# A two-layer cross-attention kernel: the second layer's scores from rows stacked by transfers, and the first layer's stack by way of scratch

### What does this kernel compute?

```python
# B=4, S=1024, F=320; layer 0: 20 heads of 16; layer 1: 8 heads of 40, 60 context rows and 4 more
def L0(x, enc):                          # enc: 64 rows of 192 a batch
    q, k, v = heads(x @ Wq, 20), heads(enc @ Wk, 20), heads(enc @ Wv, 20)
    probs = softmax(q @ k.T / sqrt(16)); probs = probs / probs.sum(-1)
    return merge(probs @ v) @ Wo + bo + x
def L1(x, enc):
    e, ca = enc[:, :60], enc[:, 60:]
    hs = mha(x @ Wq, e @ Wk, e @ Wv)                     # 8 heads
    ca_q1 = einsum('btc,th->bch', ca, Wq_ca)[:, indices]
    ca_hs1 = mha(ca_q1, x, x)
    ca_hs2 = mha(ca_hs1 @ Wq, ca @ Wk_ca, ca @ Wv_ca)
    return (hs + ca_hs2) @ Wout + b_out + x
x = L0(x, ctx_768); x = L1(x, ctx_768)
```

### What does the change do?

The second layer's scores are computed from two stacked operands. KS1 holds the keys of every head in three segments of 40 rows (high, high, low) and a row of ones, and is loaded from scratch once a batch; QS1 holds the queries (high, low, high) and, in row 120, the maxima. A pair of heads is now two matmuls of 121 rows, one for each head, where KS1 has zeros in the columns of the other. QS1 is filled by 16 transfers of one head each from q1H and q1L, two copies of the first segment into the third, and one transfer of the maxima. It shares its memory with the exponentials and the outputs of the second layer.

The first layer's stack no longer goes by 30 transfers: six store q0H and q0L in scratch in HBM, and when these have landed, three load the segments from there. The ScalarE queue issues none of them any more. KB1L, the masked low keys, and its multiplications on GpSimd are gone. The order of the steps is changed in the three sections: in the start section and the loop's first scores steps stand later, with other steps between the maxima and them; in the last section the channel maxima stand ahead of the scores and not between them. In the loop, the scores of the next batch's first half still stand right behind their maxima.

```diff
+SEG1 = [slice(D1 * i, D1 * i + D1) for i in range(3)]
+MAX1 = slice(3 * D1, 3 * D1 + 1)
...
@@ -192,13 +195,13 @@
          ("reciprocals0", 0, 0), ("attend0", 0, 0, 5), ("rec_split0", 0, 0), ("attend0", 0, 0, 6), ("normalize0", 0, 0), ("split_o0", 0, 0), ("hold", 0, 8), ("output0", 0, 0, 0),
          ("output0", 0, 0, 1), ("output0", 0, 0, 2),
          ("split_weights", 2, "W1"), ("tables", 1), ("context_done",), ("load_keys1", 0), ("load1", 0), ("keys1", 0), ("tokens1", 0), ("split1", 0, 0), ("project0", 0, 1, 0), ("project0", 0, 1, 1),
-         ("project0", 0, 1, 2), ("third_rows", 0, 1, 0), ("handover", 0, 0), ("weights_ready",), ("project1", 0, 0, 0), ("maxima0", 0, 1, 0),
-         ("project1", 0, 0, 1), ("third_rows", 0, 1, 1), ("maxima0", 0, 1, 1), ("project1", 0, 0, 2), ("third_rows", 0, 1, 2), ("hold", 0, 5), ("maxima0", 0, 1, 2),
+         ("project0", 0, 1, 2), ("handover", 0, 0), ("weights_ready",), ("project1", 0, 0, 0), ("maxima0", 0, 1, 0),
+         ("project1", 0, 0, 1), ("maxima0", 0, 1, 1), ("project1", 0, 0, 2), ("hold", 0, 5), ("maxima0", 0, 1, 2),
          ("maxima0", 0, 1, 3), ("naturals", 0, 0, 0), ("naturals", 0, 0, 1), ("naturals", 0, 0, 2),
          ("naturals", 0, 0, 3), ("shift0", 0, 1), ("maxima1", 0, 0, 0), ("maxima1", 0, 0, 1), ("maxima1", 0, 0, 2),
-         ("maxima1", 0, 0, 3), ("hold", 0, 5), ("shift1", 0, 0), ("scores1", 0, 0, 0),
-         ("scores1", 0, 0, 1), ("scores1", 0, 0, 2), ("attend0", 0, 1, 0), ("scores1", 0, 0, 3), ("attend0", 0, 1, 1),
-         ("sums1", 0, 0), ("reciprocals1", 0, 0), ("attend0", 0, 1, 2), ("values1", 0, 0), ("attend0", 0, 1, 3),
+         ("maxima1", 0, 0, 3), ("shift1", 0, 0), ("attend0", 0, 1, 0), ("attend0", 0, 1, 1), ("attend0", 0, 1, 2),
+         ("scores1", 0, 0, 0), ("scores1", 0, 0, 1), ("scores1", 0, 0, 2), ("scores1", 0, 0, 3), ("attend0", 0, 1, 3),
+         ("sums1", 0, 0), ("reciprocals1", 0, 0), ("values1", 0, 0),
          ("attend0", 0, 1, 4), ("reciprocals0", 0, 1), ("attend0", 0, 1, 5), ("rec_split0", 0, 1), ("attend0", 0, 1, 6),
          ("normalize0", 0, 1), ("rec_split1", 0, 0), ("split_o0", 0, 1), ("normalize1", 0, 0), ("output0", 0, 1, 0),
...
+          ("maxima0", 1, 0, 0), ("channel_maxima", 0, 2),
+          ("maxima0", 1, 0, 1), ("maxima0", 1, 0, 2), ("scores1", 0, 1, 0), ("channel_maxima", 0, 3), ("scores1", 0, 1, 1),
+          ("scores1", 0, 1, 2), ("scores1", 0, 1, 3),
+          ("sums1", 0, 1), ("reciprocals1", 0, 1), ("rec_split1", 0, 1), ("maxima0", 1, 0, 3),
           ("values1", 0, 1), ("channel_maxima", 0, 4), ("shift0", 1, 0), ("load_keys1", 1), ("normalize1", 0, 1),
...
+        ("channel_maxima", 0), ("shift1", 1), *(("channel_maxima", i) for i in range(1, 6)), ("scores1", 1, 0), ("scores1", 1, 1), ("scores1", 1, 2), ("scores1", 1, 3),
+        ("sums1", 1), ("reciprocals1", 1), ("rec_split1", 1), ("values1", 1), ("channel_maxima", 6),
...
+        KS1 = sb("KS1_sb", [P, H1, 2, NK], F32R)
...
-        PO = sb("PO1", [P, (3 + PAIRS1) * HALF])
-        o1 = PO[:, 0:3 * HALF].rearrange("p (t n) -> p t n", t=3)
-        P1 = PO[:, 3 * HALF:].rearrange("p (t n) -> p t n", t=PAIRS1)
-        rec1 = sb("rec1", [P, P])
-
+
+
+        QS1 = loaded("QS1", "PO1", [P, H1, HALF])
+        PO = home["PO1"][:].rearrange("p n c -> p (n c)")
+        slots = home["PO1"][:].rearrange("p (n two) c -> p two n c", two=2)
+        P1, o1 = slots[:, 0], slots[:, 1, 0:3]
...
                 R0.wait_read(sp, b, "q", s, t)
-                for j, p in enumerate(pairs_of(t)):
-                    r = slice(32 * j, 32 * j + 32)
-                    lo = q0L[r, t] if t < 2 else q0H[64 + 32 * j:96 + 32 * j, t]
-                    for seg, x in zip(SEG, (q0H[r, t], lo, q0H[r, t])):
-                        if isinstance(b, int) and seg is SEG[2]:
-                            continue
-                        sp.dma_start(QS0[seg, p].bitcast(F32), x.bitcast(F32)).then_inc(stack_here, 16)
+                rows = slice(P * t, P * t + FT[t])
+                lo = q0L[:, t] if t < 2 else q0H[FT[2]:P, t]
+                for part, x in enumerate((q0H[0:FT[t], t], lo)):
+                    sp.dma_start(scr["Q0"][part, rows], x.bitcast(F32)).then_inc(stack_out, 16)
+                if t < 2:
+                    return
+
+
+                sp.wait_ge(stack_out, (b * 2 + s) * 96 + 96)
+                for seg, part in zip(SEG, (0, 1, 0)):
+                    sp.dma_start(QS0[seg].bitcast(F32), scr["Q0"][part].rearrange("(p r) c -> r p c", p=PAIRS0))\
+                        .then_inc(stack_here, 16)
...
             def store_context():
                 sp.wait_ge(fill_read, 2 * KEY_FILLS + 1)
+                sp.dma_start(scr["KT"][1, :, 0], kT[1][0][:].bitcast(F32)).then_inc(stored, 16)
                 for part in range(2):
-                    sp.dma_start(scr["KT"][1, :, part], kT[1][part][:].bitcast(F32)).then_inc(stored, 16)
+                    for t in range(3):
+                        sp.dma_start(scr["KH1"][part, TILE1 * t:TILE1 * t + ROWS1[t]],
+                                     kT[1][part][0:ROWS1[t], :, t].bitcast(F32)).then_inc(stored, 16)
...
             def load_keys1(b):
 
-                if not isinstance(b, int):
-                    sp.wait_ge(blocks1_ready, b * 7)
-                sp.dma_start(KT1[:], keys_of(b, 1)).then_inc(keys1_here, 16)
+                if isinstance(b, int):
+                    sp.wait_ge(cleared, 3 + H1)
+                else:
+
+                    R1.wait_full(sp, b - 1, "sT", 1, PAIRS1 - 1)
+                sp.dma_start(KT1[:], keys_of(b, 1)[:, 0]).then_inc(keys1_here, 16)
                 sp.dma_start(TOK[:], scratch("TOK", b)).then_inc(keys1_here, 16)
+                for seg, part in zip(SEG1, (0, 0, 1)):
+                    for i in range(2):
+                        k = scr["KH1"][part, :, bass.ds(b, 1)].rearrange("(p i r) o k -> r i p (o k)", i=2, r=D1)[:, i]
+                        sp.dma_start(KS1[seg, i:H1:2, i].bitcast(F32), k).then_inc(stacked_keys, 16)
...
             def project1(b, s, t):
+
+                R1.wait_read(sp, b, "q", s, t)
+                if t == 2:
+                    project1_channel(b, s)
+                heads = range(HEAD1[t], HEAD1[t] + HEADS1[t])
+                for seg, x, landed in ((SEG1[0], q1H, first1_here[t // 2]), (SEG1[1], q1L, stack1_here)):
+                    for j, h in enumerate(heads):
+                        sp.dma_start(QS1[seg, h].bitcast(F32), x[D1 * j:D1 * j + D1, t].bitcast(F32)).then_inc(landed, 16)
                 if t < 2:
                     return
 
-                R1.wait_read(sp, b, "q", s, 2)
+
+                u = b * 2 + s
+                for landed, h in zip(first1_here, (slice(0, HEAD1[2]), slice(HEAD1[2], H1))):
+                    n = 16 * (h.stop - h.start)
+                    sp.wait_ge(landed, u * n + n)
+                    sp.dma_start(QS1[SEG1[2], h].bitcast(F32), QS1[SEG1[0], h].bitcast(F32)).then_inc(stack1_here, 16)
+
+            def project1_channel(b, s):
                 for seg, src in enumerate((q1H, q1L, q1H)):
                     sp.dma_start(GS[HT * seg:HT * seg + HT, half(s)].bitcast(F32),
                                  src[96:P, 2].bitcast(F32)).then_inc(gs_here, 16)
+
+            def shift1(b, s):
+                R1.wait_read(sp, b, "maxT", s)
+                sp.dma_start(QS1[MAX1].bitcast(F32), nmaxT1[:].bitcast(F32)).then_inc(shift1_here, 16)
...
-                for i, (dst, x, y) in enumerate(key_blocks(KB1H, KT1[:, 0], mKB1, tiles1)
-                                                + key_blocks(KB1L, KT1[:, 1], mKB1, tiles1)):
+                for i, (dst, x, y) in enumerate(key_blocks(KB1H, KT1, mKB1, tiles1)):
...
-            def third_rows(b, s, t):
-
-                act.wait_ge(q0_hi, (b * 2 + s) * 3 + (t + 1))
-                for j, p in enumerate(pairs_of(t)):
-                    act.dma_start(QS0[SEG[2], p].bitcast(F32), q0H[32 * j:32 * j + 32, t].bitcast(F32))\
-                        .then_inc(third_here, 16)
...
+                dve.wait_ge(cleared, 3)
+                for h in range(H1):
+                    nc.vector.memset(KS1[96:P, h, h % 2, 0:K1].bitcast(F32), 1.0).then_inc(cleared, 1)
...
-                    if isinstance(b, int):
-                        pe.wait_ge(stack_here, (s + 1) * 2 * PAIRS0 * 16)
-                        pe.wait_ge(third_here, (s + 1) * PAIRS0 * 16)
-                    else:
-                        pe.wait_ge(stack_here, (u * 3 * PAIRS0 + PAIRS0) * 16)
+                    pe.wait_ge(stack_here, u * 48 + 48)
...
             def scores1(b, s, p):
                 if p == 0:
-                    pe.wait_ge(blocks1_ready, b * 7 + 6)
-                    R1.wait_read(pe, b, "maxT", s)
-                parts = []
-                for i, (t, pair) in enumerate(COMBOS):
-                    if pair == p:
-                        kh = KB1H[:, 2 * i:2 * i + 2].rearrange("p h k -> p (h k)")
```

(68 more changed lines are left out.)

7 lines of the change are left out of this document (1 added, 6 removed), and 3 rows, old and new, of the table STEADY.

### What did one profiled run look like?

The page is one execution under the profiler, slowest core; times in us unless marked ns, Lnnn a source line. Parts: engine busy times, 40 slices in busy tenths (PEclk is TensorE's granted clock), DMA queues, the critical chain, the costliest instruction groups (busy, mean ns, idle before and its releaser), DMA issues.

```text
span 687.0 us, 10851 instructions
## 1 busy us (share of the span) xinstructions
PE 624.0 (91%) x3763; PEld 425.3 (62%) x3763; DVE 360.7 (52%) x658; ACT 294.3 (43%) x587; POOL 96.3 (14%) x79
## 2 busy tenths in 40 slices
PE   6999889998999988998999998998999998989795
PEld 4776665675556656675556665675557665664464
DVE  4656442756762545656752545556763445556403
ACT  2325426433455454443455454533454454523161
POOL 5331600050040020050040020050040010000000
PEclk9789999999999999999999989999999999999998
DMA  8936450025101340124101331015101340000002
GB/s 273 289 99 215 116 137 2 20 47 137 37 3 39 88 144 31 26 48 131 37 2 43 87 122 49 21 46 139 37 2 37 84 122 12 1 12 1 1 1 76
DMA packets 35279, 48.43 MB, mean 70 GB/s; under 512 B 13139, under 2 KB 17667, under 8 KB 35232
## 3 DMA queue, kind: packets, MB, share of 16 engines
q1 hardware_dynamic: 33024, 41.72, 22.0%
q0 software_dynamic: 1248, 4.72, 2.2%
q10 hardware_dynamic: 960, 1.31, 0.7%
HBM read 17.85 MB, written 9.60 MB: 40 GB/s over the span
## 4 chain that ended last, share of the span: by engine, by line
PE 70%; DVE 12%; ACT 6%; issue 6%; DMA 3%; SPq 1%; POOL 1%; ACTq 0%; DVEq 0%; POOLq 0%
PE bank L1210 50%; PE bank L1426 7%; PE bank L1143 3%; PE bank L1294 3%; DVE nmax L973 2%; DVE cmax L1077 2%; DVE nmax L1045 1%; DMA QS<-nmaxT 1%; ACT recH L751 1%; PE bank L1253 1%; PE bank L1341 1%; DMA X_sb<-in_xT 1%; PE bank L1158 1%; ACT PO L803 1%; PE bank L1354 1%
## 5 line engine op out<-in xcount | busy, mean ns | idle before, releaser
L1077 DVE TENSOR_REDUCE cmax<-bank 128x1 f32<-128x512 f32 x96 | 60.6, 680 | 18.8 <-PE bank L1210 18.7
L832 ACT ACTIVATE PO<-bank 128x384 f32<-128x384 f32 x128 | 54.0, 501 | 36.8 <-PE bank L1210 36.4
L743 ACT ACTIVATE loaded_P<-bank 128x512 f32<-128x512 f32 x80 | 43.1, 599 | 45.3 <-PE bank L1210 44.9
L658 POOL TENSOR_TENSOR XL<-X_sb,XH 128x1024 fp32r<-128x1024 f32 x8 | 19.3, 2415 | 261.0 <-ACT XH L708 261.0
L1426 PE MATMUL bank<-PO,X1N_sb 128*64 128x192 f32 x512 | 52.0, 335 | 0.0
L973 DVE TENSOR_REDUCE nmax<-bank 128x8 f32<-128x512 f32 x64 | 40.8, 681 | 20.2 <-PE bank L1210 20.1
L1210 PE MATMUL bank<-GS_sb,CAS_sb 127*128 127x512 f32 x96 | 38.4, 455 | 5.7 <-DVE cmax L1077 2.8
L1426 PEld LDWEIGHTS bank<-PO,X1N_sb 128*64 128x64 f32 x512 | 32.6, 136 | 14.3 <-issue 9.4
L1025 DVE SCALAR_TENSOR_TENSOR X_sb<-bank,bo_sb,X_sb 128x512 f32<-128x512 f32 x24 | 18.0, 749 | 41.6 <-PE bank L1210 41.5
L1210 PE MATMUL bank<-CAS_sb,GS_sb 128*128 128x384 f32 x128 | 36.5, 375 | 2.2 <-ACT PO L832 1.8
L1037 DVE TENSOR_TENSOR q1L<-bank,q1H 128x512 fp32r<-128x512 f32 x24 | 16.6, 691 | 39.8 <-ACT q1H L784 39.8
(11 more groups left out here) (178 smaller groups left out, 1313.5 us busy)
## 6 DMA issues: line engine op xcount, KB each, us to landing
QS<-q0H SPq DMA_DIRECT2D x156, 64.0 KB, 2.0
X_sb<-in_xT POOLq DMA_DIRECT2D x6, 768.0 KB, 6.4
QS<-q0L SPq DMA_DIRECT2D x64, 64.0 KB, 2.0
out_T<-x1T SPq DMA_DIRECT2D x8, 512.0 KB, 3.1
X_sb<-in_xT SPq DMA_DIRECT2D x2, 768.0 KB, 8.4
QS<-q0H ACTq DMA_DIRECT2D x20, 64.0 KB, 4.2
QS<-nmaxT SPq DMA_DIRECT2D x8, 160.0 KB
scratch_V<-early_V SPq DMA_DIRECT2D x1, 1280.0 KB, 7.4
```

The source lines that it names most:

```text
L658: nc.gpsimd.tensor_tensor(XL[:], X[:, 0:2, half(s)], XH[:, 0:2].bitcast(F32), ALU.subtract)\
L743: R0.read(nc.scalar.activation(P0[:, i], R0.bank("sT", s, i)[:], ACT.Exp, scale=SCALE0), "sT", s, i)
L832: R1.read(nc.scalar.activation(PCA[:, n % CSLOTS], R1.bank("csT", p, kt)[:, 0:PC], ACT.Exp, scale=SCALE1), "csT", p, kt)
L1077: R1.read(nc.vector.tensor_reduce(cmax2[:, m, s:s + 1], R1.bank("cmax", m, s)[:], axis=AX.X, op=ALU.max), "cmax", m, s)
```

### How fast was the old version?

| | |
|---|---|
| time, median of 3 | 689.76 us (687.44 to 690.03) |
| profiled execution: time, span | 688.71 us, 687.0 us |
| TensorE (PE) busy | 624.0 us, 91%; granted clock 0.97 of full |
| VectorE (DVE), ScalarE (ACT), GpSimd (POOL) busy | 52%, 43%, 14% |
| chain that ended last | PE 70%, DVE 12%, ACT 6%, issue 6%, DMA 3% |
| reductions of maxima on DVE | 64 of 681 ns and 96 of 680 ns |
| transfers | 48.43 MB, mean 70 GB/s; queue q1 33024 packets, 41.72 MB |

### Did it help?

The kernel now needs 16.1% more time.

| | before | after |
|---|---|---|
| time, median | 689.7 us | 797.7 us (796.2 to 802.3, 4 runs) |
| ratio | | 1.161, 95% interval 1.155 to 1.166 |
| profiled execution: time, span | 688.71 us, 687.0 us | 798.88 us, 797.0 us |
| PE busy; span less busy | 624.0 us; 63.0 us | 641.3 us; 155.7 us |
| granted clock | 0.97 | 0.876 |

The kernel became 108 us slower. The head of the page after: busy time, granted clock in 40 slices, packets, and the chain by engine.

What follows compares the result with a forecast made beforehand. TensorE, busy 91% of the span with 70% of the chain, was taken to bound the kernel. 690 - 35 (matmuls) + 8 + 15 + 2 (waits for transfers) = 680 us, taken as 679, 80% range 662 to 696.

Steps and rivals of the forecast that it cites:

- 35 us of TensorE go: Second layer's scores: 152 matmuls costing 62.3 us become 64 at 0.40 to 0.44 us each, 27 us.
- waits for transfers give back 25 us: Charges for waiting: 8 us in three loop halves, 15 us in the other three, 2 us in start and last section.
- A wait of 5 us in each of three turns for the maxima behind the first layer's loads: Loop: maxima queue behind first layer's stores and 1,920 KB of loads; 5 us charged in each of three halves, 15 us.
- where I had 13: Loop's three halves with steps between: the maxima land some 13 us later, behind the first layer's stores and loads.
- where I had 7 or 8: Same three halves: steps moved ahead of the scores, bound by 0.68 us reductions, fill 7 or 8 us.
- My strongest rival: Scratch loads and second stack hold the one queue 7 us longer in each of three turns: 700 us; no own chance given.
- 2.5 us for the maxima's transfer in the three halves with no steps between them and the scores: Loop: the new maxima transfer takes 2 us or more after issue; 2.5 us charged in each of three halves, 8 us.
- 2 us for the start and the last section: Start's first stack and the last section's bunched channel maxima may cost 2 us more.
- The first layer's way by scratch: Loop: queue stores the first layer's queries, waits, issues three loads, then the maxima; charged within 5 us each, 15 us.

### Why was the prediction wrong?

The prediction was 679 us, 662 to 696, with 0.74 for faster; it came out at 797.7 us. It held that 35 us of TensorE go with 88 matmuls, and that waits for transfers give back 25 us.

The main cause of the measured outcome is the one SyncE queue. The second layer's scores had no transfer in their way and now have 19 a half, and three more (for GS) that were there before stand between them. They go out through the same queue as the first layer's stores and loads, one behind the other. TensorE waits 89 us longer than before for four kinds of transfer of that queue (the maxima of both layers, the copies within QS1, GS, which holds the channel part's queries, and VW, a table loaded once a batch), of the 93 us by which its idle time grew. With the maxima alone given to ScalarE's queue the kernel took 749.8 us instead of 797.7; with the second layer's stack cut from 18 transfers to 8 it took 744.4 us; with both, 710.4 us (one run each). That accounts for 87 of the 108 us. The cut kernels leave out part of the second layer's queries; TensorE does the same matmuls in them.

Point by point:

- 35 us of TensorE go (failed, mis-sized). I multiplied 88 matmuls by their mean duration of 0.40 us. Those durations overlap. The trace of before shows it (start, duration):

```profile
271.37 0.39 PE L1210 MATMUL bank<-q1H,KB1H_sb 128*128 128x512 f32 x1
271.60 0.39 PE L1210 MATMUL bank<-q1L,KB1H_sb 128*128 128x512 f32 x1
271.83 0.39 PE L1210 MATMUL bank<-q1H,KB1L_sb 128*128 128x512 f32 x1
```

  One starts every 0.23 us, so the 88 are 20 us of TensorE. That figure stood in the trace and would have left the forecast at 695 us, no longer faster. The Trainium skill (Perfetto Trace Analysis, Identifying the Most-Contended Engine) warns that busy time of matmuls is not a good measure of how near a kernel is to its bound, because pipelined ones look smaller in the trace. That it misleads is so here, but the other way: the rows are 0.39 us long and 0.23 us apart, so they look larger than they are worth.

- A wait of 5 us in each of three turns for the maxima behind the first layer's loads (right mechanism, mis-sized). The waits were about 14 us each, and 44.0 us with the rest of the scores' waits for the maxima. With the maxima's transfer issued by ScalarE's queue these 44.0 fell to 2.3 us. I had the loads' 10 us, but took the queue to be free when the first layer's queries q0 were ready. It was 16 us deep in the second layer's stack: the first store went out at 357.7 us, after 21 issues in a row from 341.6. The maxima were copied by 359.5 us, issued at 369.7 and there at 379.9; half of the delay is the turn in the queue, half the loads ahead. So they landed 20.4 us after the copy, where I had 13, and the steps moved ahead of the scores filled 6.0 us of it, where I had 7 or 8. The stack ahead in the queue is the smaller part of this wait: the last queries were ready at 359.7 us and their stores went out at 363.6, and with that stack cut three of these waits were still 11 us. The stores, their landing and the loads are the larger part.

- The stack's own issue time (left out, and the step that decided the sign). I counted the bytes and the landing time of the new transfers, not what it costs to issue them: 0.72 us each for 40 rows. The waits that come of it are those for GS (15.3 us against 1.7), for the copies within QS1 (14.2), for VW behind the same issues (6.2), and 11.2 us in the start section, where the first layer's maxima are issued behind the second layer's stack. With the stack cut, GS has 0.7 us, the wait ahead of the first layer's scores in the start section 5.1, and those for VW and the copies are gone. For the copies the share of the issue time stays open: the cut made them shorter too, and in the change whole the scores start 5.7 us after the last copy's issue. My strongest rival named this queue, and gave it 7 us a turn more than charged; a turn is 23.1 us longer on the mean, where the 22 matmuls taken out of it are worth 5 us.

- 2.5 us for the maxima's transfer in the three halves with no steps between them and the scores (held). Once the stack was cut and the maxima went by ScalarE's queue, 3.0 us were left at each of these three places; the trace names no releaser for them, but the scores start 2.3 us after ScalarE's queue issues the maxima. In the change whole they are hidden in the wait for the copies, 4.6 to 4.8 us.

- 2 us for the start and the last section (failed). 40.6 us of the loss lie ahead of the first copy of the channel maxima, which takes in the start section and the first turn's stalls of 3.1 us for GS and 14.1 for the maxima; in the start section itself 11.2 us are waited for the first layer's maxima. In the last section GS is waited for 6.2 us, where it was 1.7, and the second layer's maxima 1.8 us. With both relieved 12.8 us remain ahead of that first copy; 3.4 us may come from the way by scratch, as one execution of the kernel before with that part alone shows. What makes up the rest was not tried.

- The first layer's way by scratch (a harm only to what stands behind it, as charged). In the kernel before, where the second layer's maxima need no transfer, it costs nothing: 688.3 against 688.1 us, ratio 0.994 to 1.001. In the changed kernel the direct transfers are worse by 17 us. In the loop, from the first row of that stack to the maxima, 30 issues take 22 us where stores, wait and loads take 12; and 9.5 of the 17 us lie ahead of the first channel maxima, in a start section in which ScalarE's queue had issued a third of these transfers before the change.

- The clock (not foreseen). The granted clock fell from 0.97 to 0.876. It was 0.50 in the wait from 366 to 379 us and 0.54 from 119 to 126 us, behind the wait in the start section, where matmuls start 0.43 us apart, at the lower of the two levels (1.2 GHz), instead of 0.23. TensorE's busy time is 17 us longer for 93 matmuls less, 38 us more than their number explains at 0.23 us each. With spare matmuls in the waits the clock was 0.941 and the kernel took 787.7 us: only 10 us of the 108 come back in that one run, and 5 against the kernel before on the same chip. That the rest cost nothing, because the queue sets when the next wait ends whatever TensorE does before it, fits with this but was only argued. Where the waits themselves were shortened, busy time came back too: of the 87 us gained by both reliefs together, 17.5 are TensorE's busy time (641.3 to 623.8 us).

The sum of causes is not a sum of single gains: 48 and 53 us from the two reliefs make 87 together, as one would expect where a queue that is less full also brings the maxima forward. With both, 21 us more than before remain: 12.8 ahead of the first channel maxima and 2.9 a turn. All of it is idle time, 84.8 us against 63.0; 10.7 us of waits in the start section and 3.0 us at each of three scores steps are seen in that run's trace. TensorE is busy as long as before the change (623.8 and 624.0 us), so the 20 us that fewer matmuls should save do not show even there; at a granted clock of 0.923 the others run slower. Whether a higher clock would bring those 20 us, and whether the moved steps cost anything besides, was not tried.

### What carries over to other kernels?

Before an operand is built by transfers instead of by matmuls, count the issues in each queue between two points of the loop, at the time that the trace shows for one issue, and put them in the queue's order: here the last small transfer paid for all that stood ahead of it. A small transfer on which the busiest engine waits belongs in another queue than the bulk; here that alone was worth 48 us. What a matmul is worth is the distance to the next one's start in a dense stretch, not its duration.

### What did the runs show of the hardware?

- In the changed kernel an issue on SyncE's queue takes about 0.59 us for a 32-row transfer of 64 KB from tile to tile and 0.72 us or somewhat more for one of 40 rows. The same issue can take several times as long: the first of the first layer's stores took 2.17 us right behind the 21 issues of the second layer's stack (at 357.7 us) and 0.43 us in the start section (at 87.7 us). The six stores of keys in the start section took 17.7 us. What makes an issue long was not tried.

```profile
53.27 13.73 SPq L540 DMA_DIRECT2D scratch_KH<-early_kT1H  x3
67.05 3.99 SPq L540 DMA_DIRECT2D scratch_KH<-early_kT1L  x3
```

- A 16 KB transfer issued right behind 1.9 MB of loads in the same queue landed after 10.2 us, as the start of the matmul that waited for it shows; the same transfer behind 64 KB ones, in the run whose first layer's stack went from tile to tile, after 2.3 us. The Trainium skill (DMA: Bandwidth & Descriptors, Issuing engines are not separate DMA queues) says that starting transfers from several engines saves only the time of starting them, and that this is usually small beside the transfer. The first half is in keeping with the runs: by ScalarE's queue the maxima went out 9 us ahead of the loads, so none ran beside them, and what was saved is the place in line; how they would land beside loads from another queue no run shows. The second half does not hold here: 0.59 us of issue stand beside some 2 us to the landing of 64 KB, 21 issues took 16 us, and a place in line was worth 48 us of the kernel.

- Keeping TensorE at work through the waits held the granted clock up (0.941 instead of 0.876) and shortened the 121-row matmuls from 588 to 516 ns on the mean, but the kernel by 10 us at most, where the slower matmuls had added some 38 us to its busy time.
